# A graph layer in three hops: node products are kept in DRAM, and the last hop gathers them

## The chip, the cores and the metric

The kernel runs on one core of a Trainium2 chip. The metric is the device time of one execution in microseconds (us). The core has TensorE (PE in the rows; PEld is its weight load), VectorE (DVE), ScalarE (ACT), GpSimd (POOL) and SyncE (SP), and 16 DMA engines that all queues share. "Granted clock" is TensorE's clock as a share of its upper level.

## The reference, cut to what matters

N = 50000 nodes with 256 features and E = 25000 edges, sorted by destination. A first part (three graph convolutions with batch norms, a residual and a layer norm) gives `z`, one row of 256 for each node. The change is in the second part alone:

```python
def spmm(v):
    return segment_sum(edge_weight[:, None] * v[src], dst, num_segments=N)
hops = []; h = z
for _ in range(3):
    h = spmm(h)
    hops.append(h)
X = stack([z] + hops, axis=2)             # (N, 256, 4)
y = einsum('nik,iok->no', X, weight)      # z W0 + hop1 W1 + hop2 W2 + hop3 W3
out = layernorm(z + y)
```

A node without incoming edges has zeros in all three hops, so its result is `layernorm(z + z W0)`.

## The kernel before, in words

Blocks run one after the other, each with a program per engine and semaphores between the engines; the order of the instructions of each engine is written out by hand. The first blocks sort edges and number the slots, then come a block over all nodes that builds a Gram matrix, three passes for the graph convolutions, a dense block that writes `z` to DRAM as `z_rows` (50176 rows of 260 floats: 256 features and 4 with a slot number), and last `hop_pass(1)`, `hop_pass(2)` and `hop_pass(3)`, which the diff touches.

The edges are cut into ET = 196 tiles of 128 slots, the nodes into 392 tiles of 128. In every hop pass, for each edge tile `u`: POOL gathers 128 source rows with an indirect DMA (from `z_rows` in the first hop, from `hop1` and `hop2` after it; seven buffers, line 1784; slots whose source has no row in the table are skipped). VectorE builds a 128 x 128 mask times edge weight (line 2002), and TensorE multiplies mask and rows (line 1943), which sums the edges of each destination within the tile. ScalarE copies the sum out of PSUM to `h` (line 1869).

In the first and second hop SP stores `h` to the table of that hop (line 1817). TensorE has time left there, and it is filled with `NodeTiles`: half of the 392 node tiles in each of the two passes, one per edge tile. SP loads four tiles of `z_rows` in a transfer (`load`, line 1678, three buffers); TensorE transposes a tile (`turn`, line 1698) and multiplies it by W0 (`product`, line 1706); VectorE adds `z` (`add`, line 1623) and takes the statistics; ScalarE normalizes into `ln.o` (line 1657, 12 buffers); SP stores four tiles in a transfer straight to the output (`store`, line 1683). The sum itself lies in `ln.t`, four buffers, and is dropped. So after two hops each node has the result of a node without edges.

The third hop writes the nodes that have edges once more. For each edge tile POOL issues three indirect DMAs: the gather of rows of `hop2` (line 1784), the gather of the destinations' rows of `z_rows` into `zi` (line 1789, four buffers, behind a wait on the add of four tiles before), and the scatter of finished rows to the output (line 1775, seven tiles late). SP loads the tile's rows of `hop1` and `hop2` (line 1849) and stores the first and the last row of `h` (lines 1841 and 1842). TensorE's turn for tile `u` is: segment sum; four transposes into PSUM `pT[0]` (two of `zi`, two of the `hop1` rows, line 1954); the product of tile `u-2` (line 1924), eight f32 matmuls of 128 x 128 by 128 x 256 that sum z W0 + hop1 W1 + hop2 W2 + hop3 W3, 16 records in the trace; four transposes of the `hop2` rows and of `h` of tile `u-1` (lines 1931 and 1934). VectorE copies `pT[0]` to `xT` (line 2044) and ScalarE `pT[1]` (line 1875). Then VectorE adds `zi` to the product, and the layer norm follows as in `NodeTiles`. 196 destinations at tile borders, whose edges lie in two tiles, are done at the end of the pass in the same way on 2 x 98 rows (lines 1970 to 2082).

Of the kernel before, what the change touches and what calls it, by code (L numbers as in the profile page):

```python
# [41 lines left out]
def build_program(nc, d):  # L42

    with ExitStack() as ctx:
# [27 lines left out]
        zrow = dram("z_rows", (NPAD, ZW))  # L72
        xown = dram("own_rows", (NSLOT, F))
        hop1 = dram("hop1", (NSLOT, F))
        hop2 = dram("hop2", (NSLOT, F))
# [1532 lines left out]
        class TileNorm:  # L1608
            def __init__(self, c2, name, results=RING):
                def tmp(x, shape):  # L1610
                    return c2.enter_context(nc.sbuf_tensor(f"{name}_{x}", shape, F32))
                self.results = results
                self.t, self.o = tmp("t", [P, RING, F]), tmp("o", [P, results, F])
                self.st, self.mv = tmp("st", [P, RING, 6]), tmp("mv", [P, RING, 2])
                self.pad = tmp("pad", [P, 1])
                self.sd, self.rs, self.nm = tmp("sd", [P, RING]), tmp("rs", [P, RING]), tmp("nm", [P, RING])
                self.add_done, self.st_done, self.mv_done, self.sd_done, self.r_done, self.rs_done, self.ready = [
                    sem(f"{name}_{x}") for x in ("add", "stats", "mv", "sd", "r", "rs", "normed")]

            def add(self, dve, u, r, a, b, waits):  # L1620
                if waits:
                    dve.wait_ge(self.ready, u - 3)
                nc.vector.tensor_tensor(self.t[:, r, :], a, b, ALU.add).then_inc(self.add_done, 1)  # L1623

            def stats(self, dve, u, r):
                dve.wait_ge(self.add_done, u + 1)
                nc.vector.bn_stats(self.st[:, r, :], self.t[:, r, :]).then_inc(self.st_done, 1)

# [26 lines left out]
            def normed(self, act, u, r):  # L1655
                act.wait_ge(self.rs_done, u + 1)
                nc.scalar.activation(self.o[:, u % self.results, :], self.t[:, r, :], ACT.Identity, bias=self.nm[:, r:r + 1], scale=self.rs[:, r:r + 1]).then_inc(self.ready, 1)

        class NodeTiles:
            def __init__(self, c2, name, base):
# [9 lines left out]
                self.src = zrow.rearrange("(s p q) f -> s p (q f)", p=P, q=4)  # L1672
                self.dst = d["out"].rearrange("(s p q) f -> s p (q f)", p=P, q=4)

            def load(self, sp, g):
# [4 lines left out]
            def store(self, sp, g):  # L1680
                b = 4 * (g % 3)
                sp.wait_ge(self.ln.ready, 4 * g + 4)
                sp.dma_start(self.dst[g + self.base], self.ln.o[:, b:b + 4, :].rearrange("p q f -> p (q f)")).then_inc(self.stored[g % 3], 16)

            def all_stored(self, sp):
                for b in range(3):
                    sp.wait_ge(self.stored[b], 16 * len(range(b, EI, 3)))

            def rows(self, u):
# [25 lines left out]
            def add(self, dve, u, r, waits):  # L1715
                dve.wait_ge(self.mm_done, u + 1)
                self.ln.add(dve, u, r, self.pz[r % 2][:], self.rows(u), waits)

# [6 lines left out]
        def hop_pass(k):  # L1725
# [6 lines left out]
            with ExitStack() as c2:  # L1732
# [14 lines left out]
                else:  # L1747
                    ins = tmp("ins", [P, RING, 2, F])
                    zi = tmp("zi", [P, RING, ZW])
                    z_in = sems("h3_zin")  # L1750
                    xT = tmp("xT", [P, RING, 8, P])
                    zs, sT, st_, so = tmp("zs", [H2, 2, ZW]), tmp("sT", [P, 2, 8, H2]), tmp("st", [H2, 2, F]), tmp("so", [H2, 2, F])
                    sst, smv, ssd, srs = tmp("sst", [H2, 2, 6]), tmp("smv", [H2, 2, 2]), tmp("ssd", [H2, 2]), tmp("srs", [H2, 2])
# [7 lines left out]
                with nc.Block() as block:  # L1761
                    @block.gpsimd
                    def _(pool):
# [3 lines left out]
                        if k == 3:  # L1767
                            for x in range(2):
                                pool.indirect_dma_start(zs[:, x, :], None, zrow, bass.IndirectOffsetOnAxis(ap=snodeh[:, x:x + 1], axis=0),  # L1769
                                                        bounds_check=node_top, oob_is_err=False).then_inc(s_z, 16)  # L1770
# [7 lines left out]
                        for u in range(ET):  # L1778
# [7 lines left out]
                            if k == 3:  # L1786
                                if u >= RING:
                                    pool.wait_ge(ln.add_done, u - 3)
                                pool.indirect_dma_start(zi[:, u % RING, :], None, zrow, bass.IndirectOffsetOnAxis(ap=dstJ[:, u:u + 1], axis=0),  # L1789
                                                        bounds_check=node_top, oob_is_err=False).then_inc(z_in[u % RING], 16)  # L1790
                                if u >= 7:
                                    scatter(u - 7)
# [20 lines left out]
                    def _(sp):  # L1813
                        if k < 3:
# [6 lines left out]
                            for u in range(ET):  # L1821
                                if u >= 3:
                                    store(u - 3)
                                if u % 4 == 3 and u // 4 + 2 < EI:
                                    nodes.load(sp, u // 4 + 2)
                                if u % 4 == 2 and u >= 10:
                                    nodes.store(sp, (u - 10) // 4)
# [5 lines left out]
                            for p, t in ((0, fr), (P - 1, lr)):  # L1833
                                sp.dma_start(t[:], by_tile[p]).then_inc(s_in, 16)
                            for g in (EI - 2, EI - 1):
                                nodes.store(sp, g)
                            nodes.all_stored(sp)
# [22 lines left out]
                    def _(act):  # L1860
# [10 lines left out]
                        def turned(u):  # L1871
                            act.wait_ge(tb_done, u + 1)
                            if u >= RING:
                                act.wait_ge(mm_done, u - 3)
                            nc.scalar.activation(xT[:, u % RING, 4:8, :], pT[1][:], ACT.Copy).then_inc(xb_ready, 1)  # L1875

# [37 lines left out]
                    def _(pe):  # L1914
                        pe.wait_ge(init, 2 if k == 3 else 1)

                        def product(u):
# [3 lines left out]
                            if u >= 2:  # L1921
                                pe.wait_ge(ln.add_done, u - 1)
                            for c in range(8):
                                last = pe.matmul(pz[u % 2][:], xT[:, r, c, :], kept_w[c // 2][:, c % 2, :], start=(c == 0), stop=(c == 7))  # L1924
                            last.then_inc(mm_done, 1)
# [11 lines left out]
                        for u in range(ET):  # L1937
# [10 lines left out]
                            else:  # L1948
                                pe.wait_ge(in3[r], 32 * (u // RING) + 32)
                                pe.wait_ge(z_in[r], 16 * (u // RING) + 16)  # L1950
                                if u >= 1:
                                    pe.wait_ge(xa_ready, u)
                                for c in range(4):
                                    last = pe.transpose(pT[0][:, c, :], (zi[:, r, P * c:P * c + P] if c < 2 else ins[:, r, 0, P * (c - 2):P * (c - 2) + P]), ident[:])  # L1954
                                last.then_inc(ta_done, 1)
# [16 lines left out]
                        if k == 3:  # L1972
                            pe.wait_ge(s_z, 32)
                            pe.wait_ge(xb_ready, ET)
                            for x in range(2):
                                if x == 0:
                                    pe.wait_ge(s_h, 2)
                                else:
                                    pe.wait_ge(s_turned, 2)
                                for c in range(8):  # L1980
                                    of = (zs, *shop)[c // 2]
                                    last = pe.transpose(pT[c // 4][:, c % 4, 0:H2], of[:, x, P * (c % 2):P * (c % 2) + P], ident[0:H2, 0:H2])  # L1982
                                last.then_inc(s_turn, 1)
                            for x in range(2):
                                pe.wait_ge(s_turned, 2 * x + 2)
                                pe.wait_ge(ln.add_done, ET)
                                for c in range(8):
                                    last = pe.matmul(pz[x][0:H2, :], sT[:, x, c, :], kept_w[c // 2][:, c % 2, :], start=(c == 0), stop=(c == 7))  # L1988
                                last.then_inc(s_mm, 1)

                    @block.vector
                    def _(dve):
# [15 lines left out]
                        def add(u):  # L2008
                            dve.wait_ge(mm_done, u + 1)
                            ln.add(dve, u, u % RING, pz[u % 2][:], zi[:, u % RING, 0:F], u >= RING)  # L2010

# [6 lines left out]
                        for u in range(ET):  # L2018
# [17 lines left out]
                            else:  # L2036
# [5 lines left out]
                                if u >= RING:  # L2042
                                    dve.wait_ge(mm_done, u - 3)
                                v.tensor_copy(xT[:, r, 0:4, :], pT[0][:]).then_inc(xa_ready, 1)
                        if k < 3:
# [22 lines left out]
                        if k == 3:  # L2068
                            for x in range(2):
                                dve.wait_ge(s_turn, x + 1)  # L2070
                                for b in range(2):
                                    v.tensor_copy(sT[:, x, 4 * b:4 * b + 4, :], pT[b][:, :, 0:H2]).then_inc(s_turned, 1)  # L2072
                            for x in range(2):
                                dve.wait_ge(s_mm, x + 1)
                                link(v.tensor_tensor(st_[:, x, :], pz[x][0:H2, :], zs[:, x, 0:F], ALU.add))
                                link(v.bn_stats(sst[:, x, :], st_[:, x, :]))
# [107 lines left out]
```

## Time and profile before

| what | value |
|---|---|
| time, median of 3 runs | 4568.07 us (4563.59 to 4572.88) |
| the profiled execution | 4571.06 us, its span 4569.3 us |
| mean granted clock of TensorE | 0.927 |
| PE busy | 3670.6 us (80% of the span) |
| DVE, ACT, POOL busy | 2389.9, 1989.8, 2402.5 us (52%, 44%, 53%) |
| DMA | 910.85 MB, mean 199 GB/s |

A span is from the first to the last instruction. Busy shares are means over stages with different limits, so the rows further down are taken from single stages: the first hop runs from about 2918 to 3240 us of the span, the second to about 3565, the third to the end. A matmul is pipelined, and its record is longer than the step from one to the next; the time of a group is read from the start of one group to the start of the next.

### The profile page before, as it was taken

Reading aid. Unit: us, or ns where it says so; the run is one execution under the profiler, and the core shown is the slowest. Engines: PE = TensorE matmul, PEld = TensorE weight load, DVE = VectorE, ACT = ScalarE, POOL = GpSimd, SP = SyncE. Lnnn points to the kernel's source line nnn. Section 1 sums busy time; section 2 is a strip of 40 time slices with the busy share of each in tenths; the row PEclk is TensorE's granted clock in tenths of the full one; section 3 lists DMA queues with packets and bytes.
Section 4 is the critical chain, followed back from the end, with each engine's and each line's share of the span. In section 5 each row is a group of like instructions: output and inputs, shape, how many; then the busy total and the mean of one; then the engine's idle time right before and its main releaser. Section 6 shows DMA issues by size and latency. Waiting matters only on the chain. (4 is left out here: it accounts for less than half of the span.)

```text
span 4569.3 us, 75967 instructions
## 1 busy us (share of the span) xinstructions
PE 3670.6 (80%) x17758; PEld 2901.2 (63%) x17758; DVE 2389.9 (52%) x11049; ACT 1989.8 (44%) x5298; POOL 2402.5 (53%) x2373
## 2 busy tenths in 40 slices
PE   3777667748856766676669999899799799999998
PEld 2233355646645555555547777688688688888887
DVE  4888400035543344554547777688688334343433
ACT  0055443424423332222226666699699333333332
POOL 0775444766647747767600000366566466666664
PEclk9899899979979987787779999999899899999999
DMA  4034899959958876555448888899799333333332
GB/s 124 10 44 119 249 397 391 311 159 273 274 159 214 223 204 171 165 160 166 112 133 281 283 283 281 268 350 350 232 296 297 109 114 114 115 114 115 114 116 81
DMA packets 549689, 910.85 MB, mean 199 GB/s; under 512 B 108353, under 2 KB 398576, under 8 KB 549354
## 3 DMA queue, kind: packets, MB, share of 16 engines
q1 hardware_dynamic: 439594, 682.98, 46.4%
q0 software_dynamic: 107424, 223.06, 17.5%
q8 instruction: 120, 1.97, 0.2%
q14 instruction: 199, 1.63, 0.1%
q10 hardware_dynamic: 2352, 1.21, 0.1%
HBM read 603.61 MB, written 349.88 MB: 209 GB/s over the span
## 5 line engine op out<-in xcount | busy, mean ns | idle before, releaser
L1924 PE MATMUL h_pz<-l1w,h_xT 128*128 128x256 f32 x3136 | 723.9, 384 | 1.5 <-issue 1.5
L1215 PE MATMUL a_ps<-a_xs,a_mw 128*128 128x257 f32 x1176 | 448.3, 468 | 335.3 <-issue 160.1
L1924 PEld LDWEIGHTS h_pz<-l1w,h_xT 128*128 128x128 f32 x3136 | 580.2, 190 | 86.6 <-issue 1.9
L1784 POOL DMA_INDIRECT h_xs<-z_rows,other x196 | 195.7, 999 | 731.0 <-DVE h_xs L1994 633.5
L745 PEld LDWEIGHTS a_pg<-a_ty 128*128 128x128 f32 x2352 | 503.2, 215 | 101.7 <-ACT a_ty L922 4.1
L745 PE MATMUL a_pg<-a_ty 128*128 128x260 f32 (+1 forms) x2352 | 552.4, 362 | 3.1 <-ACT a_ty L922 3.1
L829 POOL DMA_INDIRECT a_xs<-l_rows,idx x392 | 406.2, 1036 | 152.4 <-issue 102.9
L1784 POOL DMA_INDIRECT h_xs<-hop,idxh x392 | 397.0, 1013 | 169.0 <-PE h_ps L1943 89.6
L1215 PEld LDWEIGHTS a_ps<-a_xs,a_mw 128*128 128x128 f32 x1176 | 205.0, 218 | 406.7 <-issue 193.5
L1491 PE MATMUL z_pz<-hmap,z_xT 128*128 128x256 f32 x1568 | 421.2, 391 | 24.9 <-ACT z_xT L1541 24.0
L1706 PE MATMUL n_pz<-l1w,n_zT 128*128 128x256 f32 x1568 | 405.0, 381 | 0.0
L1943 PE MATMUL h_ps<-h_xs,h_mw 128*128 128x256 f32 x1176 | 354.7, 384 | 56.1 <-DMA h_xs<-hop,idxh 42.8
L922 ACT ACTIVATE a_ty<-a_ty,dinv2rep 128x257 f32<-128x257 f32 x392 | 199.5, 509 | 454.4 <-DVE a_ty L967 245.7
L967 DVE TENSOR_TENSOR a_ty<-a_ps,a_xd 128x257 f32<-128x257 f32 x392 | 167.4, 427 | 436.9 <-PE a_ps L1215 405.6
L745 PE MATMUL g_p<-g_xr,g_xm 128*128 128x260 f32 (+1 forms) x1568 | 288.9, 338 | 116.9 <-ACT g_xm L699 116.9
L1875 ACT ACTIVATE h_xT<-h_pT 128x512 f32<-128x512 f32 x196 | 117.2, 598 | 601.4 <-PE h_pT L1934 601.4
L1623 DVE TENSOR_TENSOR o_ln_t<-h_pz,h_zi 128x256 f32<-128x256 f32 x196 | 83.3, 425 | 556.6 <-PE h_pz L1924 556.6
L745 PEld LDWEIGHTS g_p<-g_xr,g_xm 128*128 128x128 f32 x1568 | 246.8, 192 | 159.1 <-ACT g_xm L699 134.7
L1789 POOL DMA_INDIRECT h_zi<-z_rows,dstJ x196 | 196.4, 1002 | 239.2 <-DVE o_ln_t L1623 237.9
L1491 PEld LDWEIGHTS z_pz<-hmap,z_xT 128*128 128x128 f32 x1568 | 268.6, 191 | 64.8 <-ACT z_xT L1541 39.1
L922 ACT ACTIVATE a_ty<-a_ty,dinvrep 128x257 f32<-128x257 f32 x196 | 99.7, 509 | 440.8 <-DVE a_ty L967 434.1
L151 POOL DMA_INDIRECT node_table<-tabv,sidx x196 | 198.7, 1014 | 167.7 <-POOLq L58 103.8
(461 smaller groups left out, 7982.9 us busy)
## 6 DMA issues: line engine op xcount, KB each, us to landing
g_xr<-in_xw SPq DMA_DIRECT2D x98, 556.0 KB
l_rows<-g_xr SPq DMA_DIRECT2D x98, 556.0 KB
l_rows<-a_ty SPq DMA_DIRECT2D x392, 139.0 KB
z_hin<-l_rows SPq DMA_DIRECT2D x98, 556.0 KB
z_rows<-z_o SPq DMA_DIRECT2D x98, 520.0 KB
n_zin<-z_rows SPq DMA_DIRECT2D x98, 520.0 KB
a_xd<-l_rows SPq DMA_DIRECT2D x392, 128.5 KB
z_xin<-in_x SPq DMA_DIRECT2D x98, 512.0 KB
```

The costliest lines, as they stand in the source:

```text
L151: pool.indirect_dma_start(self.dest, bass.IndirectOffsetOnAxis(ap=self.index[:, u:u + 1], axis=0), self.values[:, u, :], None, bounds_chec ...
L745: last = pe.matmul(pg[k][:, P * k:XW], t[:, P * k:P * k + P], y[:, P * k:XW], start=False, stop=False)
L829: pool.indirect_dma_start(xs[:, r, :], None, table_of, bass.IndirectOffsetOnAxis(ap=idx[:, u:u + 1], axis=0), bounds_check=top, oob_is_err ...
L922: nc.scalar.activation(ty[:, r, 1, 0:W1], ty[:, r, 0, 0:W1], ACT.Copy, scale=scale[:, u:u + 1]).then_inc(yt_ready, 1)
L967: v.tensor_tensor(ty[:, r, 0, 0:W1], ps[u % NPS][:, 0:W1], xd[:, r, 0:W1], ALU.add).then_inc(t_ready, 1)
L1215: pe.matmul(ps[u % NPS][:, 0:W1], mw[:, u % RING, :], xs[:, r, 0:W1], start=True, stop=True).then_inc(ps_ready, 1)
L1491: pe.matmul(pz[n][:], xT[:, n, c, :], hmap[c][:], start=(c == 0), stop=False)
L1706: last = pe.matmul(self.pz[r % 2][:], self.zT[:, r, c, :], kept_w[0][:, c, :], start=(c == 0), stop=(c == 1))
L1784: pool.indirect_dma_start(xs[:, r, :], None, table_of, bass.IndirectOffsetOnAxis(ap=idx[:, u:u + 1], axis=0), bounds_check=top, oob_is_err ...
L1789: pool.indirect_dma_start(zi[:, u % RING, :], None, zrow, bass.IndirectOffsetOnAxis(ap=dstJ[:, u:u + 1], axis=0), bounds_check=node_top, o ...
L1924: last = pe.matmul(pz[u % 2][:], xT[:, r, c, :], kept_w[c // 2][:, c % 2, :], start=(c == 0), stop=(c == 7))
L1943: pe.matmul(ps[r][:], mw[:, r, :], xs[:, u % R7, 0:F], start=True, stop=True).then_inc(ps_ready, 1)
```

## The change

A new table `q_rows` of 50176 rows of 256 floats in DRAM holds `z + z W0` of every node. In the first two hops the sum tiles `ln.t` get 12 buffers as the results have, and SP stores four of them in a transfer (`keep`), between the store of `h` and the store of the results. In the third hop the destinations' rows are gathered from `q_rows` instead of `z_rows`; they are not transposed and not multiplied. The product is left with six of eight matmuls (W1 to W3), and the add takes the gathered sum where it took `z`. The wait for the gathered rows goes from TensorE to that add. The 2 x 98 border rows are treated likewise. The diff, cut to its core:

```diff
+        qrow = dram("q_rows", (NPAD, F))
 class TileNorm:
-                self.t, self.o = tmp("t", [P, RING, F]), tmp("o", [P, results, F])
+                self.t, self.o = tmp("t", [P, results, F]), tmp("o", [P, results, F])
...
-                nc.vector.tensor_tensor(self.t[:, r, :], a, b, ALU.add).then_inc(self.add_done, 1)
+                nc.vector.tensor_tensor(self.t[:, u % self.results, :], a, b, ALU.add).then_inc(self.add_done, 1)
...
 class NodeTiles:
+                self.kept, self.q_out = qrow.rearrange("(s p q) f -> s p (q f)", p=P, q=4), sems(f"{name}_q", 3)
+            def keep(self, sp, g):
+                b = 4 * (g % 3)
+                sp.wait_ge(self.ln.add_done, 4 * g + 4)
+                sp.dma_start(self.kept[g + self.base], self.ln.t[:, b:b + 4, :].rearrange("p q f -> p (q f)")).then_inc(self.q_out[g % 3], 16)
             def add(self, dve, u, r, waits):
                 dve.wait_ge(self.mm_done, u + 1)
+                if u >= 12 and u % 4 == 0:
+                    dve.wait_ge(self.q_out[u // 4 % 3], 16 * (u // 12))
                 self.ln.add(dve, u, r, self.pz[r % 2][:], self.rows(u), waits)
 hop_pass, first two hops, SP:
+                                if u % 4 == 1 and u >= 9:
+                                    nodes.keep(sp, (u - 9) // 4)
                                 if u % 4 == 2 and u >= 10:
                                     nodes.store(sp, (u - 10) // 4)
 third hop, POOL:
-                                pool.indirect_dma_start(zi[:, u % RING, :], None, zrow, bass.IndirectOffsetOnAxis(ap=dstJ[:, u:u + 1], axis=0),
+                                pool.indirect_dma_start(zi[:, u % RING, :], None, qrow, bass.IndirectOffsetOnAxis(ap=dstJ[:, u:u + 1], axis=0),
 third hop, TensorE:
-                            for c in range(8):
-                                last = pe.matmul(pz[u % 2][:], xT[:, r, c, :], kept_w[c // 2][:, c % 2, :], start=(c == 0), stop=(c == 7))
+                            for c in range(6):
+                                last = pe.matmul(pz[u % 2][:], xT[:, r, c, :], kept_w[1 + c // 2][:, c % 2, :], start=(c == 0), stop=(c == 5))
...
-                                pe.wait_ge(z_in[r], 16 * (u // RING) + 16)
...
-                                for c in range(4):
-                                    last = pe.transpose(pT[0][:, c, :], (zi[:, r, P * c:P * c + P] if c < 2 else ins[:, r, 0, P * (c - 2):P * (c - 2) + P]), ident[:])
+                                for c in range(2):
+                                    last = pe.transpose(pT[0][:, c, :], ins[:, r, 0, P * c:P * c + P], ident[:])
 third hop, VectorE:
                         def add(u):
                             dve.wait_ge(mm_done, u + 1)
+                            dve.wait_ge(z_in[u % RING], 16 * (u // RING) + 16)
...
-                                v.tensor_copy(xT[:, r, 0:4, :], pT[0][:]).then_inc(xa_ready, 1)
+                                v.tensor_copy(xT[:, r, 0:2, :], pT[0][:, 0:2, :]).then_inc(xa_ready, 1)
```

## Rows read from the trace of the kernel before

**Rows 1.** Windows inside the three hop passes; columns as in their first line.
```profile
core 0: us, PE busy (x) PEld busy (x) DVE busy (x) ACT busy (x) POOL busy (x), PEclk, DMA share, GB/s
2960.00:3220.00 260.00, 260.00 (x1374) 225.07 (x1373) 229.80 (x1374) 241.57 (x687) 166.75 (x168) 1.00 1.01 349
3300.00:3550.00 250.00, 250.00 (x1321) 216.41 (x1321) 210.94 (x1154) 236.16 (x661) 158.63 (x159) 1.00 0.90 293
3592.00:4540.00 948.00, 946.26 (x5057) 822.26 (x5056) 378.97 (x1548) 321.22 (x776) 584.01 (x575) 1.00 0.38 113
```

**Rows 2.** The chain that ended last, shares of the span by line.
```profile
PE h_pz L1924 15%; PE h_pT L1954 2%; PE h_ps L1943 2%; PE h_pT L1931 1%; PE h_pT L1934 1%; PE h_pz L1988 0%; DMA h_xs<-hop,idxh 0%; PE h_pT L1982 0%; POOL h_zs L1769 0%; POOL out_rows L1800 0%; DVE h_xs L1994 0%; DVE h_sT L2072 0%; POOL h_xs L1784 0%; POOL h_zi L1789 0%; DVE shop L2067 0%
```

**Rows 3.** Timeline, third hop: start, duration, engine, line, operation, idle before, releaser.
```profile
4000.59 1.02 POOL L1775 DMA_INDIRECT out_rows<-o_ln_o,hidn  x1 [0.30 <-issue]
...
4001.92 1.03 POOL L1784 DMA_INDIRECT h_xs<-hop,idxh  x1 [0.31 <-issue]
...
4003.25 0.38 PE L1931 MATMUL h_pT<-ident,h_ins 128*128 128x128 f32 x2
...
4003.69 0.60 PE L1943 MATMUL h_ps<-h_xs,h_mw 128*128 128x256 f32 x2
...
4004.12 0.38 PE L1954 MATMUL h_pT<-ident,h_zi 128*128 128x128 f32 x2
...
4004.15 1.00 POOL L1789 DMA_INDIRECT h_zi<-z_rows,dstJ  x1 [1.20 <-DVE o_ln_t L1623]
...
4004.59 3.69 PE L1924 MATMUL h_pz<-l1w,h_xT 128*128 128x256 f32 x16
...
4008.11 0.38 PE L1931 MATMUL h_pT<-ident,h_ins 128*128 128x128 f32 x2
```

**Rows 4.** Timeline of TensorE, first hop, one tile.
```profile
3101.52 0.59 PE L1943 MATMUL h_ps<-h_xs,h_mw 128*128 128x256 f32 x2
3101.95 0.38 PE L1698 MATMUL n_pT<-ident,n_zin 128*128 128x128 f32 x2
3102.17 1.03 PE L1706 MATMUL n_pz<-l1w,n_zT 128*128 128x256 f32 x4
3103.04 0.59 PE L1943 MATMUL h_ps<-h_xs,h_mw 128*128 128x256 f32 x2
```

**Rows 5.** Groups of the third hop: busy us, mean ns, idle before, releasers.
```profile
L1784 POOL DMA_INDIRECT h_xs<-hop,idxh x196 | 201.4, 1027 | 60.7 <-issue 60.7
L1775 POOL DMA_INDIRECT out_rows<-o_ln_o,hidn x196 | 199.2, 1016 | 74.3 <-issue 58.5 <-ACT o_ln_o L1657 15.8
L1789 POOL DMA_INDIRECT h_zi<-z_rows,dstJ x196 | 196.4, 1002 | 239.2 <-DVE o_ln_t L1623 237.9 <-issue 1.2
L2044 DVE COPY h_xT<-h_pT 128x512 f32<-128x512 f32 x196 | 131.6, 672 | 13.1 <-PE h_pT L1954 12.0 <-issue 0.7
```

**Rows 6.** Timeline, start of the third hop: first gather and first segment sum.
```profile
3579.57 1.03 POOL L1784 DMA_INDIRECT h_xs<-hop,idxh  x1 [0.30 <-issue]
...
3582.38 1.19 PE L1943 MATMUL h_ps<-h_xs,h_mw 128*128 128x256 f32 x2 [22.13 <-DMA h_xs<-hop,idxh]
```

**Rows 7.** Timeline, end of the third hop: products of the border rows.
```profile
4549.48 9.32 PE L1988 MATMUL h_pz<-l1w,h_sT 128*98 128x256 f32 x32
```

**Rows 8.** DMA issues of SP from 2930 to 3220 us: KB each, landing where known.
```profile
hop<-h_h SPq DMA_DIRECT2D x191, 128.0 KB
out_rows<-n_o SPq DMA_DIRECT2D x47, 512.0 KB, 4.9
n_zin<-z_rows SPq DMA_DIRECT2D x46, 520.0 KB
```

**Rows 9.** Windows in the Gram block and dense block; ScalarE's group in the former.
```profile
571.00:800.00 229.00, 159.70 (x868) 135.94 (x866) 10.07 (x55) 92.92 (x219) 109.52 (x111) 0.99 1.03 394
2600.00:2700.00 100.00, 91.40 (x500) 71.12 (x499) 71.81 (x298) 64.61 (x173) 0.00 (x0) 1.00 0.86 281
...
L699 ACT ACTIVATE g_xm<-g_xr,nonU 128x256 f32<-128x256 f32 x219 | 93.3, 496 | 138.5 <-DMA g_xr<-in_xw 138.5
```

More of the change, by code:

```diff
@@ L1622, in add @@
                     dve.wait_ge(self.ready, u - 3)
-                nc.vector.tensor_tensor(self.t[:, r, :], a, b, ALU.add).then_inc(self.add_done, 1)
+                nc.vector.tensor_tensor(self.t[:, u % self.results, :], a, b, ALU.add).then_inc(self.add_done, 1)
             def stats(self, dve, u, r):
                 dve.wait_ge(self.add_done, u + 1)
-                nc.vector.bn_stats(self.st[:, r, :], self.t[:, r, :]).then_inc(self.st_done, 1)
+                nc.vector.bn_stats(self.st[:, r, :], self.t[:, u % self.results, :]).then_inc(self.st_done, 1)
             def aggregate(self, dve, u, r):
@@ L1656, in normed @@
                 act.wait_ge(self.rs_done, u + 1)
-                nc.scalar.activation(self.o[:, u % self.results, :], self.t[:, r, :], ACT.Identity, bias=self.nm[:, r:r + 1], scale=self.rs[:, r:r + 1]).then_inc(self.ready, 1)
+                nc.scalar.activation(self.o[:, u % self.results, :], self.t[:, u % self.results, :], ACT.Identity, bias=self.nm[:, r:r + 1], scale=self.rs[:, r:r + 1]).then_inc(self.ready, 1)
         class NodeTiles:
@@ L1687, in all_stored @@
                     sp.wait_ge(self.stored[b], 16 * len(range(b, EI, 3)))
+                    sp.wait_ge(self.q_out[b], 16 * len(range(b, EI, 3)))
             def rows(self, u):
@@ L1748, in hop_pass @@
                     ins = tmp("ins", [P, RING, 2, F])
-                    zi = tmp("zi", [P, RING, ZW])
+                    zi = tmp("zi", [P, RING, F])
                     z_in = sems("h3_zin")
-                    xT = tmp("xT", [P, RING, 8, P])
-                    zs, sT, st_, so = tmp("zs", [H2, 2, ZW]), tmp("sT", [P, 2, 8, H2]), tmp("st", [H2, 2, F]), tmp("so", [H2, 2, F])
+                    xT = tmp("xT", [P, RING, 6, P])
+                    zs, sT, st_, so = tmp("zs", [H2, 2, F]), tmp("sT", [P, 2, 6, H2]), tmp("st", [H2, 2, F]), tmp("so", [H2, 2, F])
                     sst, smv, ssd, srs = tmp("sst", [H2, 2, 6]), tmp("smv", [H2, 2, 2]), tmp("ssd", [H2, 2]), tmp("srs", [H2, 2])
@@ L1768, in _ @@
                             for x in range(2):
-                                pool.indirect_dma_start(zs[:, x, :], None, zrow, bass.IndirectOffsetOnAxis(ap=snodeh[:, x:x + 1], axis=0),
+                                pool.indirect_dma_start(zs[:, x, :], None, qrow, bass.IndirectOffsetOnAxis(ap=snodeh[:, x:x + 1], axis=0),
                                                         bounds_check=node_top, oob_is_err=False).then_inc(s_z, 16)
@@ L1835, in _ @@
                             for g in (EI - 2, EI - 1):
+                                nodes.keep(sp, g)
                                 nodes.store(sp, g)
@@ L1874, in turned @@
                                 act.wait_ge(mm_done, u - 3)
-                            nc.scalar.activation(xT[:, u % RING, 4:8, :], pT[1][:], ACT.Copy).then_inc(xb_ready, 1)
+                            nc.scalar.activation(xT[:, u % RING, 2:6, :], pT[1][:], ACT.Copy).then_inc(xb_ready, 1)
                         def norm(u):
@@ L1972, in _ @@
                         if k == 3:
-                            pe.wait_ge(s_z, 32)
                             pe.wait_ge(xb_ready, ET)
@@ L1979, in _ @@
                                     pe.wait_ge(s_turned, 2)
-                                for c in range(8):
-                                    of = (zs, *shop)[c // 2]
+                                for c in range(6):
+                                    of = shop[c // 2]
                                     last = pe.transpose(pT[c // 4][:, c % 4, 0:H2], of[:, x, P * (c % 2):P * (c % 2) + P], ident[0:H2, 0:H2])
@@ L1986, in _ @@
                                 pe.wait_ge(ln.add_done, ET)
-                                for c in range(8):
-                                    last = pe.matmul(pz[x][0:H2, :], sT[:, x, c, :], kept_w[c // 2][:, c % 2, :], start=(c == 0), stop=(c == 7))
+                                for c in range(6):
+                                    last = pe.matmul(pz[x][0:H2, :], sT[:, x, c, :], kept_w[1 + c // 2][:, c % 2, :], start=(c == 0), stop=(c == 5))
                                 last.then_inc(s_mm, 1)
@@ L2071, in _ @@
                                 for b in range(2):
-                                    v.tensor_copy(sT[:, x, 4 * b:4 * b + 4, :], pT[b][:, :, 0:H2]).then_inc(s_turned, 1)
+                                    w = 4 - 2 * b
+                                    v.tensor_copy(sT[:, x, 4 * b:4 * b + w, :], pT[b][:, 0:w, 0:H2]).then_inc(s_turned, 1)
                             for x in range(2):
                                 dve.wait_ge(s_mm, x + 1)
+                                dve.wait_ge(s_z, 32)
                                 link(v.tensor_tensor(st_[:, x, :], pz[x][0:H2, :], zs[:, x, 0:F], ALU.add))
```

## The prediction

> **What bounds the kernel now.** I read the table of windows first, to see which engine is full in each stage that the diff touches. [rows 1] show three stretches from inside the three hop passes: TensorE is busy for 260.00 of 260 us, 250.00 of 250 and 946.26 of 948, at a granted clock of 1.00 (the upper level, 2.4 GHz). So TensorE sets the pace of all three. The same rows differ in the DMA column: share 1.01 at 349 GB/s in the first hop, 0.90 at 293 in the second, 0.38 at 113 in the third. The change takes TensorE work out of the pass with idle DMA and adds DMA traffic to the two passes where DMA is nearly full. The chain of waits [rows 2] agrees: its largest entry is the product of the third hop, line 1924, 15% of the span.
>
> Then the timeline, for the period of one tile. In the third hop [rows 3] one turn of TensorE runs from 4003.25 to 4008.11 = 4.86 us: four transposes (4003.25 to 4003.69, 0.44), the segment-sum matmul (to 4004.12, 0.43), four more transposes (to 4004.59, 0.47), and the 16 records of eight f32 products (to 4008.11, 3.52). In the first hop [rows 4] a tile takes 3101.52 to 3103.04, 1.52 us, without a gap; the second hop's stretch is just as full with the same instructions, so I use 1.515 for both.
>
> Last, the engine that comes next in the third hop. POOL issues three indirect DMAs a tile, and the groups of that pass [rows 5] give 1.027, 1.016 and 1.002 us for one. Ahead of the first two it sits idle 60.7/196 = 0.31 and 58.5/192 = 0.30 us with nothing to wait for ("issue"); ahead of the third, the gather of z rows, it waits 237.9 us in all for VectorE's add, 1.2 a tile.
>
> **The change part by part.** *Third hop, TensorE.* Two of eight products go: 4 of 16 records, 3.52 x 4/16 = 0.88 us. Two of four transposes ahead of them go: 0.47/2 = 0.23. The turn becomes 4.86 - 1.11 = 3.75 us; over 196 tiles that would be 218 us.
>
> *Third hop, POOL.* Nothing is taken from it: it still issues three gathers or scatters a tile, now of 1024 instead of 1040 bytes a row, and the duration does not follow that (the rows of 1024 bytes from the hop table took 1.027, the z rows of 1040 took 1.002 [rows 5]). Its own period, once the wait on the add no longer fills a gap, is 1.027 + 1.016 + 1.002 + 3 x 0.305 = 3.96 us. That is more than 3.75, so POOL becomes the bound and TensorE waits 0.2 us a tile for its gathered rows. The old wait is not simply inherited. With X(u) the start of the hop gather of tile u, the segment sum starts 2.8 us later (3579.57 to 3582.38 [rows 6]; I allow 3.7). The product of tile u ends in the turn after the next, at X(u+2) + 3.7 + 0.43 + 0.23 + 2.64 = X(u+2) + 7.0, the add 0.5 later; the z gather of tile u+4, which waits for it, is due at X(u+4) + 1.3 = X(u+2) + 9.2. The wait is met 1.7 us early. The first dozen tiles run at TensorE's 3.75, until the lead of some 2.5 us is used up at 0.2 a tile. Sum: 13 x 3.75 + 183 x 3.96 = 773 us against 196 x 4.86 = 953: a gain of 180. Bounds: 172 if each POOL period is 4.0, 218 if POOL could follow TensorE.
>
> *Third hop, tail.* The products of the tiles in flight after the last gather are 2 x 0.88 shorter. The 32 records for the nodes that span tiles (9.32 us [rows 7]) become 24: -2.3. Four transposes and part of a copy go, about -0.9. Together -5, so the third hop gives 185.
>
> *Waits that move.* The wait for the z rows moves from TensorE to the add on VectorE. Queued behind the add are the weight mask of the next tile but one, the scales, the statistics and the xT copy. The rows were asked for about 14 us before that add and land in under 4 us, so it costs nothing. That copy takes 672 ns for 512 columns [rows 5] and now moves 256; VectorE is idle more than half of this pass [rows 1], so this too gives nothing.
>
> *First two hops, instructions.* The sum tile gets 12 buffers in place of four and no arithmetic is added. SP issues one more transfer per four tiles, behind a wait that was met several tiles before; the hop stores queued behind it are small and have seven buffers. On VectorE every fourth add waits for the new store of three groups before. Behind it stand the weight mask and the statistics, and TensorE's product waits for the add. The store is issued about six tiles (9 us) ahead of that wait, and the 512 KB result store, its twin, lands in 4.9 us [rows 8]. Cost nothing, unless the queue is so full that landing takes twice as long; that is the next item.
>
> *First two hops, DMA.* This is where the change pays. Per tile in the first hop: gather 133 KB, hop store 131, z load 133, result store 131, together 528 KB (at 1.515 us that is the 349 GB/s of [rows 1]). The new store adds 131: 659 KB. In the second hop 293 x 1.515 = 444 KB (many gathered rows are skipped) become 575. To hide the new store behind TensorE, the engines would have to move 435 and 380 GB/s. The nearest stretch in which DMA itself is the bound is the first block over the nodes [rows 9]: 394 GB/s at share 1.03, with ScalarE waiting 138.5 us of 229 for loads. At 394 the first hop takes 659/394 = 1.67 us a tile (+31 us over 196) and the second 1.46, still under 1.515 (nothing). The other end is the present rate of the first hop, 349: 1.89 (+73) and 1.65 (+26). The mix after the change has about 40% of its bytes in 1 KB rows (hop stores and gathers), before it 50%; the block at 394 has about a third. So I stay nearer to the 394 and allow for uneven bursts: 1.74 us a tile, +44, and +6 for the second hop. TensorE would then be about 87% busy in the first hop; the block of [rows 9] held a clock of 0.99 at 70%, so I take no loss of clock.
>
> **The sum.** 4571.06 us, the profiled execution (span 4569.3 and 1.8 around it), -185 +44 +6 = 4436. The median shown is 3 us lower, so I forecast 4434.
>
> **The rivals.** *B, the present rate is the ceiling.* Share 1.01 speaks for it: then 349 GB/s is all that this mix gets, +73 and +26 instead of +44 and +6, 4485. Against it: TensorE loses nothing at 349, and the share passed 1 at 394 as well, so the share is no measure of what is left. The Trainium skill, "DMA: Bandwidth & Descriptors", Specifications, gives a rule close to this case: memory feeds one core about 358 GB/s. By it the hops would cost +64 and +18 and the total be 4467; the 394 of [rows 9] stands above it.
>
> *C, TensorE stays the bound of the third hop* because POOL's 0.30 gaps shrink when it is pressed: 218 + 5 instead of 185, with the same DMA cost 4398. Against it: the gaps ahead of the first two DMAs are there with nothing to wait for.
>
> *D, the other side: slower.* The place is the first two hops, and the mechanism is that one more write stream lowers the rate of the DMA engines. The two hops move (659 + 575) KB x 196 = 242 MB. The gain of 185 is eaten when that takes 594 + 185 = 779 us, so from 310 GB/s down. At the 281 of the dense block [rows 9] it would take 861 us: +267, a total of 4650. For it: the dense block, which stores and loads 512 KB pieces like the new one, has share 0.86 at only 281, and the second hop 0.90 at 293. Against it: the dense block was not waiting for DMA (TensorE 91% busy), and the first hop runs 349 with even more small rows.
>
> *E, the third hop keeps part of its wait.* If gathered rows land 2 us later than I allow, the loop from gather through product and add back to the z gather sets the pace, at 4.26 us a tile for example, +59: 4493.
>
> **How the numbers follow.** My forecast 0.55 (4410 to 4460 as its own range), B 0.2, C 0.08, D 0.05, E 0.12. The range 4390 to 4510 holds the forecast, B, C and E, and leaves out D and combinations of B with E. All but D are faster by more than 0.2%, which is about what a measurement of this kernel can tell from no change: faster 0.93, same 0.02, slower 0.05.
>
> **What would show it.** In the profile after: the period of the third hop 3.96 us, POOL without a wait on the add, its three DMAs each with 0.30 ahead, and TensorE idle about 5% for gathered rows; 3.75 with a full TensorE is C, a wait of POOL on the add is E. In the first hop a period between 1.67 and 1.89 and TensorE or ScalarE waiting for DMA, with 370 to 395 GB/s; in the second hop 1.515 to 1.6. I am wrong if the first hop stays at 1.515 (the DMA had room for 435 GB/s) or goes beyond 1.9, and if the third hop leaves 3.75 to 4.0.

## The result, and the profile after

The changed kernel takes 4423.7 us (median of 4 runs, 4422.7 to 4429.9); the kernel before took 4565.83 beside it. The ratio is 0.9692 with a 95% interval of 0.9673 to 0.971. The forecast was 4434, its range 4390 to 4510. The profiled execution spans 4422.6 us against 4569.3, so 146.7 us went. The starts of the segment sums (line 1943 before, 1956 after) mark the stages in both timelines, so the difference can be laid out without a gap:

| stage | before, us | after, us | difference |
|---|---|---|---|
| up to the first segment sum of hop 1 | 2923.15 | 2921.85 | -1.3 |
| hop 1, first to last segment sum | 298.12 | 325.21 | +27.1 |
| end of hop 1 to start of hop 2 | 31.05 | 32.29 | +1.2 |
| hop 2 | 297.08 | 297.68 | +0.6 |
| end of hop 2 to start of hop 3 | 32.98 | 34.23 | +1.2 |
| hop 3 | 946.43 | 778.58 | -167.9 |
| tail of hop 3 to the end | 40.49 | 32.76 | -7.7 |

The windows of the kernel after inside the three hops (columns as in [rows 1]):

```profile
2950.00:3210.00 260.00, 243.02 (x1243) 200.78 (x1243) 208.09 (x1247) 217.51 (x622) 155.03 (x156) 1.00 1.04 398
...
3300.00:3550.00 250.00, 250.00 (x1322) 216.36 (x1320) 210.86 (x1156) 235.84 (x661) 164.82 (x166) 1.00 1.03 382
...
3620.00:4400.00 780.00, 762.73 (x3894) 632.97 (x3893) 327.31 (x1548) 321.26 (x776) 584.13 (x575) 1.00 0.46 137
```

In hop 1 TensorE, full in [rows 1], is now busy 243.02 us of 260, and DMA moves 398 GB/s where it moved 349. In hop 2 TensorE is still full and the rate rose from 293 to 382. In hop 3 TensorE has small holes, and nothing else in the row is full.

The chain that ended last still lies in the product of hop 3, 13% of the span where [rows 2] have 15%, and the transposes of the `z` rows are gone from it:

```profile
PE h_pz L1937 13%; PE h_ps L1956 2%; PE h_pT L1944 1%; PE h_pT L1966 1%; PE h_pT L1947 1%; PE h_pz L1999 0%; DMA h_xs<-hop,idxh 0%; POOL h_zs L1779 0%; POOL h_xs L1794 0%; POOL h_zi L1799 0%; POOL out_rows L1810 0%; DVE h_xs L2005 0%; PE h_pT L1993 0%; DVE h_sT L2085 0%; DVE shop L2079 0%
```

The timeline of one turn in hop 3, after (columns as in [rows 3]):

```profile
3900.93 1.03 POOL L1794 DMA_INDIRECT h_xs<-hop,idxh  x1 [0.31 <-issue]
...
3901.40 0.38 PE L1944 MATMUL h_pT<-ident,h_ins 128*128 128x128 f32 x2
...
3901.84 0.60 PE L1956 MATMUL h_ps<-h_xs,h_mw 128*128 128x256 f32 x2
...
3902.04 0.60 ACT L1888 ACTIVATE h_xT<-h_pT 128x512 f32<-128x512 f32 x1 [2.17 <-PE h_pT L1947]
...
3902.28 0.38 PE L1966 MATMUL h_pT<-ident,h_ins 128*128 128x128 f32 x2
3902.30 1.00 POOL L1799 DMA_INDIRECT h_zi<-q_rows,dstJ  x1 [0.35 <-DVE o_ln_t L1624]
3902.71 2.46 PEld L1937 LDWEIGHTS h_pz<-l1w,h_xT 128*128 128x128 f32 x12 [0.29 <-issue]
3902.74 2.83 PE L1937 MATMUL h_pz<-l1w,h_xT 128*128 128x256 f32 x12
3903.61 1.01 POOL L1785 DMA_INDIRECT out_rows<-o_ln_o,hidn  x1 [0.30 <-issue]
3904.92 1.03 POOL L1794 DMA_INDIRECT h_xs<-hop,idxh  x1 [0.31 <-issue]
...
3905.40 0.38 PE L1944 MATMUL h_pT<-ident,h_ins 128*128 128x128 f32 x2
```

The turn is 3901.40 to 3905.40 = 4.00 us (4.86 in [rows 3]). The two transposes that are left begin at 3902.28 and need 0.22, so TensorE could begin the product at 3902.50. It begins at 3902.74. What ends in between is ScalarE's copy of the four transposes of `hop2` and `h`: 3902.04 + 0.60 = 3902.64. The product cannot start without it: it loads the copied `xT` as its weights, and its first weight load (PEld) starts at 3902.71, after 0.29 us without one. From the first of these transposes to the product is 3902.74 - 3901.40 = 1.34 us, which with the product's own 2.66 (to 3905.40) makes the 4.00. In [rows 3] it is 4004.59 - 4003.25 = 1.34 as well, with two transposes more. The two that were removed had been lying beside ScalarE's copy.

POOL's groups in hop 3, after; they answer to [rows 5]:

```profile
L1794 POOL DMA_INDIRECT h_xs<-hop,idxh x196 | 201.4, 1028 | 60.6 <-issue 60.6
L1785 POOL DMA_INDIRECT out_rows<-o_ln_o,hidn x196 | 199.2, 1016 | 70.8 <-issue 55.1 <-ACT o_ln_o L1658 15.7
L1799 POOL DMA_INDIRECT h_zi<-q_rows,dstJ x196 | 196.5, 1002 | 72.1 <-DVE o_ln_t L1624 63.5 <-issue 8.5
```

The wait on the add fell from 237.9 to 63.5 us. In the turn shown it is 0.35, only 0.05 more than the 0.30 that lies ahead of every DMA of POOL. POOL is almost full, but it is still the one that waits.

In hop 1 the waits of the kernel after show what TensorE misses (columns: waiter, line, released by, us in total, times, longest):

```profile
PEld n_pT L1706 <- DMA n_zin<-z_rows: 35.4, 41, 1.3
...
PE n_pT L1706 <- DMA n_zin<-z_rows: 18.7, 37, 0.9
```

These are rows of `z` that have not landed. The kernel before has no such waits in hop 1. The product of the border rows in the tail, [rows 7], is 24 records for 32:

```profile
4406.74 5.34 PE L1999 MATMUL h_pz<-l1w,h_sT 128*98 128x256 f32 x24
```

It is 4.0 us shorter, but not for the records alone: the granted clock was 0.76 over the 32 records before and 1.00 over the 24 after (windows, columns as in [rows 1], first before, then after). The 0.76 is a mean of 0.50, the lower level of 1.2 GHz, up to 4554 us and 1.00, the upper one of 2.4 GHz, behind it:

```profile
4549.48:4558.80 9.32, 9.32 (x34) 6.43 (x32) 2.13 (x6) 0.00 (x0) 0.83 (x1) 0.76 0.06 22
4406.74:4412.08 5.34, 5.34 (x26) 3.80 (x24) 1.93 (x6) 0.00 (x0) 1.70 (x2) 1.00 0.17 59
```

In one run below (the store alone) the same 32 records ran at a granted clock of 1.00 and took 7.07 us; in another (transposes first) the 24 ran at 0.76 and took 7.03. So some 1.7 of the 4.0 us are the eight records, and 2.3 the clock, which in the runs below went either way with the old product and with the new. In both profiles TensorE had waited 1.27 us for VectorE shortly before (at 4546.12 and 4404.56), and the clock fell in one of them.

### The profile page after: what moved, and what is told of

Its sections match the earlier page's. It is cut to its first block and busy times, and to the rows that moved or that the text cites. A ratio compares the mean times of both kernels' runs of the same rounds, so it can differ in the third digit from the quotient of the medians.

```text
span 4422.6 us, 73698 instructions
## 1 busy us (share of the span) xinstructions
PE 3480.5 (79%) x16570; PEld 2698.2 (61%) x16570; DVE 2339.9 (53%) x11049; ACT 1987.3 (45%) x5298; POOL 2402.3 (54%) x2373
## 5 line engine op out<-in xcount | busy, mean ns | idle before, releaser
L1937 PE MATMUL h_pz<-l1w,h_xT 128*128 128x256 f32 x2352 | 555.3, 386 | 17.3 <-issue 1.5
L1937 PEld LDWEIGHTS h_pz<-l1w,h_xT 128*128 128x128 f32 x2352 | 431.6, 190 | 108.8 <-issue 57.9
L1714 PEld LDWEIGHTS n_pz<-l1w,n_zT 128*128 128x128 f32 x1568 | 268.8, 191 | 20.5
```

Source lines behind the costliest of these rows:

```text
L1714: last = pe.matmul(self.pz[r % 2][:], self.zT[:, r, c, :], kept_w[0][:, c, :], start=(c == 0), stop=(c == 1))
L1937: last = pe.matmul(pz[u % 2][:], xT[:, r, c, :], kept_w[1 + c // 2][:, c % 2, :], start=(c == 0), stop=(c == 5))
```

## Experiments

Theory A: hop 3 after is set by a ring, a loop of steps of which each waits for the one before, so that its length is the period: TensorE's four transposes, ScalarE's copy of them, and the product that needs it, behind which the next four transposes stand. The rival B is the prediction's: POOL's three indirect DMAs, 3.96 us with their gaps, which is very near to 4.00. For hop 1, theory C is that the DMA engines are full; the rival D is that a single transfer comes late. These letters are not those of the prediction's rivals.

**Transposes first.** The changed kernel, with a whole product between the transposes and the product that reads them:

```diff
                             else:
+                                if u >= 1:
+                                    turn_hop(u - 1)
                                 pe.wait_ge(in3[r], 32 * (u // RING) + 32)
...
                                 if u >= 2:
                                     product(u - 2)
-                                if u >= 1:
-                                    turn_hop(u - 1)
```

> The changed kernel; in the third hop TensorE's turn is reordered: the four transposes of tile u-1 (rows of hop2 and h) come before the transposes of the hop1 rows instead of after the product, so a whole product lies between them and the product that needs their copy. Theory A (a ring sets the 4.00 us: transposes, ScalarE's 0.60 us copy of them, product): the copy is covered, the period falls to POOL's own 3.96 us, TensorE waits for gathered rows, about -7 us: 4417. Theory B (POOL's three indirect DMAs set the 4.00): nothing moves, 4.00 us, 4424.

Measured: 4411.43 us (ratio to the kernel before 0.9654, 0.9638 to 0.9671), hop 3 from first to last segment sum 770.0 us instead of 778.58, 3.95 a tile. TensorE now waits for gathered rows, and POOL for nothing but its gaps (timeline):

```profile
3901.46 1.00 POOL L1799 DMA_INDIRECT h_zi<-q_rows,dstJ  x1 [0.30 <-issue]
...
3902.77 1.02 POOL L1785 DMA_INDIRECT out_rows<-o_ln_o,hidn  x1 [0.31 <-issue]
```

and its waits from 3650 to 4350 us:

```profile
PE h_ps L1956 <- DMA h_xs<-hop,idxh: 21.8, 56, 1.1
```

As A expected. Only here is POOL the bound. This version is faster than both kernels: its interval lies just below the 0.9673 to 0.971 of the changed kernel.

**No gather of the kept sums.** One of POOL's three DMAs goes; W0's part is left out of the nodes with edges:

```diff
-                                pool.indirect_dma_start(zi[:, u % RING, :], None, qrow, bass.IndirectOffsetOnAxis(ap=dstJ[:, u:u + 1], axis=0),
...
+                            v.memset(zi[:], 0.0).then_inc(init, 1)
```

> The changed kernel without the gather of the kept sums in the third hop; the add takes zeros, so W0's part is left out of the nodes with edges. POOL is left with two indirect DMAs a tile, 2.65 us. Theory A (the ring over ScalarE's copy): the period stays 4.00 us, about 4422. Theory B (POOL): it falls to TensorE's own 3.75, about 4375.

Measured: 4424.56 us in one run, hop 3 775.83 us, 3.98 a tile. The timeline has the same ring, 3902.79 to 3906.79:

```profile
3902.79 0.38 PE L1940 MATMUL h_pT<-ident,h_ins 128*128 128x128 f32 x2
...
3903.42 0.60 ACT L1884 ACTIVATE h_xT<-h_pT 128x512 f32<-128x512 f32 x1 [2.18 <-PE h_pT L1943]
...
3904.12 2.83 PE L1933 MATMUL h_pz<-l1w,h_xT 128*128 128x256 f32 x12
...
3906.79 0.38 PE L1940 MATMUL h_pT<-ident,h_ins 128*128 128x128 f32 x2
```

With a third of POOL's work gone the turn shown is the same 4.00 us, and the mean of the pass is 3.98 for 3.99. B falls.

**Both edits together.**

> Both edits together: transposes first, and no gather of the kept sums (W0's part is left out of the nodes with edges). If A is right about the ring and POOL is the next limit, neither is left and the third hop runs at TensorE's own 3.75 us, about 4375. If B is right the same 3.75 comes already without the reorder. A period above 3.8 would mean a third limit that neither theory names.

Measured: 4375.72 us in one run, hop 3 714.53 us, 3.66 a tile, a little under the 3.75 worked out for TensorE alone. (That the total meets 4375 is chance: hop 3 lost 64 us, but in this run the first hop began 9 us later and the tail took 7 us longer.) So there are three limits close together: the ring at 4.00, POOL at 3.95, TensorE at 3.66. A change that lifts one shows the next.

**Only the transposes removed.** The kernel before without the two transposes of the `z` rows and with all eight products; the two with W0 take zeros, so that part is missing for nodes with edges (the edit cut to its core):

```diff
-                                for c in range(4):
-                                    last = pe.transpose(pT[0][:, c, :], (zi[:, r, P * c:P * c + P] if c < 2 else ins[:, r, 0, P * (c - 2):P * (c - 2) + P]), ident[:])
+                                for c in range(2, 4):
+                                    last = pe.transpose(pT[0][:, c, :], ins[:, r, 0, P * (c - 2):P * (c - 2) + P], ident[:])
```

> The kernel before; in the third hop only the two transposes of the z rows are left out (the wait for those rows goes to the add), while all eight products stay; the two products with W0 take zeros, so that part is left out of the nodes with edges. Theory A (the ring from the transposes of hop2 and h over ScalarE's copy to the product was already tight before): the period stays 4.85 us, about 4566. The prediction's sum (each transpose removed is time saved on TensorE, 0.23 a tile): 4.63 us, about 4521.

Measured: ratio 1.0011 (1.0 to 1.0021), hop 3 944.2 us against 946.43. A tile still takes 4.86 us in the timeline:

```profile
3900.18 0.60 ACT L1875 ACTIVATE h_xT<-h_pT 128x512 f32<-128x512 f32 x1 [3.04 <-PE h_pT L1934]
...
3900.42 0.38 PE L1953 MATMUL h_pT<-ident,h_ins 128*128 128x128 f32 x2
...
3900.85 3.32 PEld L1924 LDWEIGHTS h_pz<-l1w,h_xT 128*128 128x128 f32 x16 [0.29 <-issue]
3900.88 3.69 PE L1924 MATMUL h_pz<-l1w,h_xT 128*128 128x256 f32 x16
...
3905.74 3.69 PE L1924 MATMUL h_pz<-l1w,h_xT 128*128 128x256 f32 x16
```

The copy ends at 3900.78 and the product starts 0.10 us later, as in the kernel after; where the two transposes were, the weight loads now pause for 0.29. The removed 0.23 us of TensorE's work a tile, 45 us by the prediction's sum, gave 2 in hop 3 and nothing that the total shows.

**The reorder alone, on the kernel before** (the first diff, with nothing else changed):

> The kernel before with the reorder alone: in the third hop the four transposes of hop2 and h come ahead of the other four instead of after the product. Theory A' (the ring over ScalarE's copy bound the third hop already before, level with TensorE's own work or above it): the period falls from 4.85 to TensorE's own sum, 3.66 as measured with neither limit, plus two transposes (0.22) and four records (0.88) = 4.76, about -17 us. The prediction's reading (TensorE itself was full at 4.85): no change within 3 us.

Measured: ratio 0.9938 (0.9922 to 0.9955), hop 3 924.94 us instead of 946.43, 4.74 a tile. So the kernel before, whose TensorE was busy 946.26 of 948 us [rows 1], was not at TensorE's own pace. The weight loads show where the 0.11 us a tile went. First the kernel before, with the copy that its product needs:

```profile
4003.89 0.60 ACT L1875 ACTIVATE h_xT<-h_pT 128x512 f32<-128x512 f32 x1 [3.03 <-PE h_pT L1934]
...
4004.23 0.25 PEld L1954 LDWEIGHTS h_pT<-ident,h_ins 128*128 128x128 f32 x2
...
4004.56 3.32 PEld L1924 LDWEIGHTS h_pz<-l1w,h_xT 128*128 128x128 f32 x16
...
4007.90 0.36 PEld L1931 LDWEIGHTS h_pT<-ident,h_ins 128*128 128x128 f32 x2
```

Then the reordered one:

```profile
4002.91 0.25 PEld L1956 LDWEIGHTS h_pT<-ident,h_ins 128*128 128x128 f32 x2
...
4003.12 3.32 PEld L1924 LDWEIGHTS h_pz<-l1w,h_xT 128*128 128x128 f32 x16
...
4006.47 0.41 PEld L1943 LDWEIGHTS h_ps<-h_xs,h_mw 128*128 128x128 f32 x2
```

From the product's first weight load to that of the next group it is 3.34 us before and 3.35 reordered, the same. From the weight loads of the last two transposes to that of the product it is 0.33 and 0.21. So the whole difference lies ahead of the product: before, the copy ends at 4004.49, and the weight load that needs it starts at 4004.56, as in the kernel after 0.07 us behind the copy. TensorE's matmul records overlap, as 3.69 us for a product that takes 3.52 shows, so its busy time hides a wait this short.

**Four buffers for the loads of `z` rows** in hops 1 and 2, each load asked for four tiles earlier:

```diff
-                self.zin, self.zT = tmp("zin", [P, 3, 4, ZW]), tmp("zT", [P, RING, 2, P])
+                self.zin, self.zT = tmp("zin", [P, 4, 4, ZW]), tmp("zT", [P, RING, 2, P])
...
-                                if u % 4 == 3 and u // 4 + 2 < EI:
-                                    nodes.load(sp, u // 4 + 2)
+                                if u % 4 == 3 and u // 4 + 3 < EI:
+                                    nodes.load(sp, u // 4 + 3)
```

> The changed kernel with four buffers in place of three for the loads of z rows in the first two hops, each load asked for four tiles earlier. Theory C (the DMA engines are full at about 398 GB/s in the first hop): the period stays 1.66 to 1.67 us, total 4420 to 4427; TensorE's wait goes from the z rows to another transfer or stays. Theory D (the load lands late, its three buffers are too few): the first hop goes to 1.52 to 1.58, total 4395 to 4407.

Measured: 4426.89 us (ratio 0.9688, 0.9672 to 0.9704), hop 1 322.74 us against 325.21. The waits for `z` rows are no longer among the longest of hop 1. The longest there that is put down to a DMA, first gather apart, is now ScalarE's for the stores of `h`:

```profile
ACT h_h L1882 <- DMA hop<-h_h: 16.2, 34, 1.5
```

The wait moved and all but 2.5 us of the time stayed, as C expected; D falls.

**The store alone, and half of it.** The kernel before with the new store and nothing that reads it, whole and with two of four tiles in each transfer (the diff leads from the first to the second):

```diff
-                sp.dma_start(self.kept[g + self.base], self.ln.t[:, b:b + 4, :].rearrange("p q f -> p (q f)")).then_inc(self.q_out[g % 3], 16)
+                sp.dma_start(self.kept[g + self.base][:, 0:2 * F], self.ln.t[:, b:b + 2, :].rearrange("p q f -> p (q f)")).then_inc(self.q_out[g % 3], 16)
```

> The kernel before with only the new store of the sums in the first two hops; the third hop is as before and reads none of it. Theory C (DMA full at about 398 GB/s): first hop 1.67 us a tile, +27 us, second hop +1 to +3, third hop unchanged: about 4595.

> As the store alone, but each transfer takes two of its four tiles: the same number of transfers and waits, half the bytes; half of the rows of the new table are left unwritten and nothing reads them. Theory C (bytes against a ceiling of 398 GB/s): 594 KB a tile need 1.49 us, under TensorE's 1.515, so the first hop is back at 1.52 to 1.53 and the total at 4566 to 4571. Theory D' (the extra transfer, its place in SP's queue or its wait costs, not its bytes): half or more of the 27 us stays, 4580 to 4593.

Measured: the whole store has a ratio of 1.0076 (1.0059 to 1.0093) and hop 1 at 325.88 us, with hop 2 as before (296.45); half of it 1.0008 (0.9997 to 1.0019) and 297.80 us. The windows from 2960 to 3200 us, first of the whole store and then of the half:

```profile
2960.00:3200.00 240.00, 223.67 (x1142) 184.51 (x1143) 189.80 (x1139) 199.08 (x570) 141.36 (x142) 1.00 1.04 396
```

```profile
2960.00:3200.00 240.00, 239.66 (x1266) 207.20 (x1265) 211.49 (x1264) 222.41 (x632) 154.28 (x155) 1.00 1.04 393
```

The same transfers, waits and places in SP's queue cost nothing with half the bytes. It is bytes against some 397 GB/s: 593 KB a tile (528 and half of the new 131) still fit beside 1.515 us of TensorE, 659 do not. Whether the 16 engines stop there or the memory behind them, no run here tells.

## Why the prediction was right, and where it was not

The total and its sign were right: a pass with idle DMA lost TensorE work, and passes with room for part of the new traffic paid for the rest. How near the total came, 4423.7 us for 4434, is partly luck: hop 3 with its tail gave 9 us less than forecast, hops 1 and 2 cost 20 us less.

*Third hop, TensorE.* The two products were worth what the step gave them: 0.86 a tile (4.86 to 4.00) for the 0.88 worked out. The step that failed is "Two of four transposes ahead of them go: 0.23": they gave 0, because the copy by ScalarE ended no sooner. The transposes alone, taken out of the kernel before, show it. The error behind it is the first reading, "TensorE sets the pace", from 946.26 busy us of 948: TensorE was already waiting 0.11 us a tile for that copy. The 0.60 us copy was not in the sum at all. The sign named for the pass, TensorE idle about 5% for gathered rows, did not come: by its matmul records it was idle 2% (762.73 us of 780), and what it waited for was the copy.

*Third hop, POOL.* "POOL becomes the bound" was wrong for this kernel. Its period was sized well, 3.96 against the 3.95 that showed once the ring was lifted, and it happens to lie 0.04 us from the ring; so the third hop came to -167.9 where -180 was forecast, just short of the lowest bound given, 172: about the right size for a wrong reason. By the prediction's own mark ("a wait of POOL on the add is E") its rival E would have been read from the 63.5 us, but late rows were not the cause: with that gather gone the period stayed. Its rival C fell: the gaps of 0.30 are there when POOL is the bound.

*Tail.* -7.7 for -5, but 2.3 of it is the clock; the eight records gave some 1.7 where 2.3 was forecast, because [rows 7] had part of them at the lower clock.

*Moved waits and instructions.* Worth nothing, as said: half the bytes with the same waits cost 0.08%, within the interval. In the third hop POOL still waits for the add, as shown, but without that gather and its wait the turn took the same 4.00.

*DMA.* The ceiling was chosen too low: 1.74 us a tile was taken between 1.67 (394 GB/s) and 1.89 (349); measured are 1.67 and 398. So hops 1 and 2 with their ends cost 30 us and not 50, which made up for the third hop. The prediction's rival B fell, with hop 1 at 398 GB/s. The limit of about 358 GB/s (the Trainium skill, "DMA: Bandwidth & Descriptors", Specifications) did not hold for this program's one core, which moved 398. The prediction's rival D, 310 or less, was far off. The clock stayed at 1.00 in hop 1, with TensorE 93% busy.

*Sums.* They hold but for 2 us: the totals of rivals B and C stand on 4436, the others on 4434.

## What to carry to other kernels

A busy engine is not yet an engine at its own pace: before an instruction is counted as a gain, take the next instruction that waits for another engine's copy and check whether that copy still ends in time without it; if it was covered just so, the gain is zero. Here one whole product between producer and consumer, a change of order alone, was worth 0.6% on the old kernel and 8.6 us of hop 3 on the new one.

Where traffic is added beside a full engine, work out the rate that would hide it and compare it with the highest rate that any stage of the trace holds, not with the rate or the share of the stage itself. Here the 394 GB/s of the Gram block gave 1.67 us a tile, and 1.67 was measured.

## What was not expected of the hardware

The DMA share says little about what is left. Hop 1 ran at share 1.01 with 349 GB/s before, and at 1.04 with 393 GB/s at no loss of time (half the store); hop 2 went from 293 GB/s at 0.90 to 382 at 1.03 with TensorE still full. Three very different mixes, the Gram block of [rows 9], hop 1 and hop 2 after, sit between 382 and 398 GB/s at 1.03 or 1.04, though in hop 2 after, TensorE is the one that is full.
